# LSTM stages: ScalarE's copies of a later step's inputs placed after the tanh instead of before it

### What does this kernel compute?

```python
def step(carry, x_t):
    h, c = carry
    g = x_t @ Wih.T + h @ Whh.T + bias
    i, f, gg, o = jnp.split(g, 4, axis=-1)
    c = sigmoid(f) * c + sigmoid(i) * jnp.tanh(gg)
    h = sigmoid(o) * jnp.tanh(c)
...
for p in range(1, MAX_SKIP + 1):          # MAX_SKIP = 4
    nw = Tv // p
    wins = h[:, :nw * p, :].reshape(Bv * nw, p, Hd)
    last = _lstm_last(Wih[p - 1], Whh[p - 1], bih[p - 1], bhh[p - 1], wins)
    idx = jnp.arange(nw) * p + (p - 1)
    h = h.at[:, idx, :].set(last.reshape(Bv, nw, Hd))
```

### Which lines change?

The copies put behind a unit are issued after that unit's tanh, not between its last gate and the tanh. The copies, their sizes, their buffers and the units that they are assigned to stay as they were.

```diff
                 for s in range(PERIOD[z]):
                     for a in range(2):
                         gates(z, it, a, s)
+                        tanh_c(z, it, a, s)
                         if isinstance(it, int):
                             for later in behind[z, it, 2 * s + a]:
                                 pack(*later)
-                        tanh_c(z, it, a, s)
```

### Where does the old version spend its time?

The page is one execution under the profiler, slowest core; times in us unless marked ns, Lnnn a source line. Parts: engine busy times, 40 slices in busy tenths (PEclk is TensorE's granted clock), DMA queues, the critical chain, the costliest instruction groups (busy, mean ns, idle before and its releaser), DMA issues.

```text
span 1348.6 us, 21370 instructions
## 1 busy us (share of the span) xinstructions
PE 1112.0 (82%) x5298; PEld 738.4 (55%) x5298; DVE 1085.9 (81%) x4252; ACT 811.7 (60%) x2043; POOL 170.6 (13%) x477
## 2 busy tenths in 40 slices
PE   5888888777741656449999999999999999899997
PEld 4666676666631555428878884333333444544444
DVE  6888888888899999856895666887777777678887
ACT  2344444444541676302247668887779999897884
POOL 4333333333450000002200000000000000000000
PEclk9999999999995576659999999999999999999999
DMA  8200000000000000000000000000000000002113
GB/s 242 81 1 1 1 1 1 1 1 1 1 1 0 0 0 0 0 0 0 0 1 0 0 0 0 0 0 0 0 0 0 0 0 0 1 1 60 34 47 109
DMA packets 23039, 19.94 MB, mean 15 GB/s; under 512 B 788, under 2 KB 17848, under 8 KB 22968
## 3 DMA queue, kind: packets, MB, share of 16 engines
q1 hardware_dynamic: 22968, 19.22, 5.1%
HBM read 10.83 MB, written 8.39 MB: 14 GB/s over the span
## 4 chain that ended last, share of the span: by engine, by line
DVE 41%; PE 38%; ACT 13%; issue 7%; DVEq 1%; ACTq 0%; POOL 0%; POOLq 0%
PE bank L666 38%; DVE work L935 15%; ACT work L630 7%; DVE step_cols L935 3%; DVE step_cols L1042 2%; ACT work L638 2%; DVE work L1109 2%; ACT work L494 2%; DVE work L1111 2%; DVE work L1034 1%; DVE work L1359 1%; DVE H L1378 1%; DVE work L1365 1%; DVE work L1363 1%; DVE H L935 1%
## 5 line engine op out<-in xcount | busy, mean ns | idle before, releaser
L666 PE MATMUL bank<-work 128*128 128x1 f32 (+46 forms) x1050 | 291.3, 409 | 76.3 <-DVE work L935 52.3
L666 PEld LDWEIGHTS bank<-work 128*128 128x128 f32 x1050 | 241.1, 317 | 128.6 <-DVE work L935 114.1
L935 DVE SCALAR_TENSOR_TENSOR work<-work 128x12 f32<-128x12 f32 (+5 forms) x718 | 241.9, 366 | 79.6 <-ACT work L638 75.4
L630 ACT ACTIVATE work<-bank,bias_cols,sign_tmp 128x512 f32<-128x512 f32 (+2 forms) x364 | 248.6, 760 | 31.0 <-PE bank L666 30.6
L666 PE MATMUL bank<-work,split_weights 128*128 128x512 f16 (+2 forms) x768 | 172.4, 371 | 5.4 <-DVE work L1378 4.3
L666 PEld LDWEIGHTS bank<-work,split_weights 128*128 128x128 f16 x768 | 71.6, 98 | 94.3 <-DVE work L1378 10.3
L494 ACT COPY work<-bank 128x128 f32<-128x128 f32 (+63 forms) x127 | 27.2, 214 | 156.0 <-PE bank L666 156.0
L638 ACT ACTIVATE work<-work 128x512 f32<-128x512 f32 (+2 forms) x132 | 81.5, 622 | 51.9 <-DVE work L1365 26.9
L935 DVE SCALAR_TENSOR_TENSOR work<-work,step_cols 128x1 int32<-128x1 int32 x252 | 56.1, 223 | 51.8 <-ACT step_cols L497 47.1
L666 PE MATMUL bank<-H,split_weights 128*128 x336 | 81.3, 393 | 8.4 <-ACT work L630 6.3
L666 PE MATMUL bank<-pack_tile,split_weights 128*128 128x512 f16 x360 | 82.5, 379 | 4.5 <-ACT work L630 4.5
(11 more groups left out here) (316 smaller groups left out, 2167.2 us busy)
## 6 DMA issues: line engine op xcount, KB each, us to landing
out_dram<-X SPq DMA_DIRECT2D x32, 256.0 KB, 2.3
w<-in_L_gnn_W_dram SPq DMA_DIRECT2D x2, 64.0 KB
wg<-in_L_gnn_Wg_dram SPq DMA_DIRECT2D x2, 64.0 KB
X<-in_x_dram SPq DMA_DIRECT2D x8, 0.5 KB, 10.8
adj_s<-in_adj_dram SPq DMA_DIRECT2D x1, 64.0 KB, 1.9
bias_rows<-in_L_gnn_b_dram SPq DMA_DIRECT2D x2, 0.5 KB
bias_rows<-in_L_gnn_bg_dram SPq DMA_DIRECT2D x2, 0.5 KB
bias_rows<-in_L_gnn_bih_dram SPq DMA_DIRECT2D x1, 8.0 KB
```

The source lines that it names most:

```text
L630: A_.activation(unit(gate_slot[a][gi], z), unit(bank[4 * a + gi], z), GATE_FUNC[gi], bias=bias_cols[:, c:c + 1], scale=1.0 if p == 1 else ...
L666: return T.matmul(dst, lhsT, rhs, start=kw.get("start", True), stop=kw.get("stop", True))
L935: return D.scalar_tensor_tensor(dst, in0, scalar, in1, op0, op1)
```

### How long did it take before?

| | |
|---|---|
| median of three runs | 1351.11 us (1349.73 to 1351.22) |
| the profiled execution: own time, span | 1350.27 us, 1348.6 us |
| PE busy | 1112.0 us (82%) |
| DVE busy | 1085.9 us (81%) |
| ACT busy | 811.7 us (60%) |
| mean granted TensorE clock | 0.933 |

### What did the forecast say?

The prediction took TensorE and ScalarE as both nearly full in stage 3, with ScalarE setting the pace after the change. Its sum was 1351.1 + 9 (stage 3) + 3 (stage 5 turns) = 1363 us, range 1355.5 to 1371.

### Faster or slower?

The kernel now needs 1.3% more time.

| | before | after |
|---|---|---|
| median of four runs | 1350.61 us | 1367.62 us |
| ratio | | 1.0126 (95% interval 1.0114 to 1.0138) |
| the profiled execution: own time, span | as above | 1367.1 us, 1365.4 us |
| PE, DVE, ACT busy | as above | 1118.3, 1091.0, 813.8 us |
| mean granted TensorE clock | as above | 0.947 |

The change costs 17.0 us. The work is the same: ScalarE is busy 813.8 us where it was 811.7. To see where the time went, the next table takes the tanh of the first unit of each round as a mark (read from the timelines of both kernels) and gives the time from mark to mark, the last row up to the last tanh of all.

The account below looks back on a forecast made before the run.

Parts of the forecast that it names:

- The tanh gains almost nothing by going first: Four-gate unit, stage 3: the tanh waits another 0.23 us for VectorE after the 1.08 us copy, so moving first gains almost nothing.
- The stage-3 round, forecast 27.8 us: Stage 3: four-gate units go from 4.46 to about 5.1 us, two short ones stay near 3.7; 27.8 against 25.80 us.
- +9 forecast: Stage 3: about 2 us more per round over four and a half rounds, +9 us.
- TensorE and ScalarE nearly full: Stage-3 round before the change: of 25.80 us TensorE is busy 24.75, ScalarE 24.00, leaving ScalarE 1.80 us to spare.
- The other side: Earlier tanh lets VectorE run ahead, delayed gates still meet TensorE's pace; time stays about 1350 us; chance of same 0.10.
- The rival: Stage 3, set up for the experiments: TensorE still sets the pace, its longer wait at each round's turn costs; no chance given.
- The forecast of about 1 us for each of three turns: Stage 5, turn of a round: TensorE already waited 1.15 us for a gate; the later gate costs +3 us in all.
- The step that was short: The sum over stages: only stage 3 (+9 us) and three turns of stage 5 (+3 us) were given a cost.
- the spare time of 1.69 us: Stage 5: ScalarE idles 1.69 us before each unit's gates, claimed to be enough for the copy.

### Why was the prediction right, and where its sum was short?

The change made the kernel slower by 17.0 us, from 1350.61 to 1367.62 us (ratio 1.0126, interval 1.0114 to 1.0138). The prediction said slower, 1363 us, with a range of 1355.5 to 1371.

**The main cause.** In the kernel before, ScalarE's copy of about 1 us lay in the time in which ScalarE waited for VectorE's cell state anyway. Behind the tanh it stands ahead of the next unit's gates, VectorE waits for these (0.40 to 0.42 us at its first operation of the cell state in four of a round's six units), and ScalarE idles 0.80 us where it waited 0.23. A unit of stage 3 takes 5.03 us from tanh to tanh, not 4.46, and a round 27.69, not 25.80. With the copies cut to a twelfth and the order left changed, the rounds went back to 25.74 to 25.76 us: it is the copy's length in this place that costs. With the copies moved in stage 3 alone the kernel took 1360.25 us, 9.7 us more, of which the stage-3 rounds bear 8.9.

**"The tanh gains almost nothing by going first": right.** The tanh already waited 0.23 us for VectorE after the copy, so an earlier place in ScalarE's order could not start it earlier. One short unit of a round is an exception: there the copy itself held up the tanh, and with copies of a twelfth behind the tanh that unit fell from 3.45 to 3.14 us.

**The stage-3 round, forecast 27.8 us: right, by parts that were not.** The forecast let four units of four gates grow from 4.46 to 5.1 us. Four units of 4.46 and the short ones of 3.45 and 3.82 give 25.1 us, not the 25.80 measured before; that gap was overlooked. The unit that ends a round took 5.15 us already, since VectorE's hidden-state writes into the strided array take longer there, and it stayed at 5.14; that the forecast 5.1 suits this unit too is luck. Three units grew by 0.57 to 0.58 us and one short one by 0.19: 1.9 us per round. There were five such rounds, not four and a half, +9.5 us against +9 forecast, about 0.6 of it from a lowered clock in the fifth.

**"TensorE and ScalarE nearly full" as the bounds of the kernel before: right for TensorE by a hair, and VectorE was left out.** TensorE was busy 24.75 of a round's 25.80 us, and the chain of waits runs through 73 of its products, 15.70 us. But with 16 of a round's 114 products taken out the round still took 25.77 us, because VectorE's six operations back to back (3.80 us) and the tanh between them (0.66 us) take 4.46 us in a unit of four gates by themselves; the two limits lie 0.03 us apart. ScalarE was no such limit in the unit of four gates, since its copy fell into a wait; with the copies cut to a twelfth and put behind the tanh the round took 25.74 us, and there gates wait for TensorE again. The Trainium skill, Perfetto Trace Analysis, Identifying the Most-Contended Engine, says that matmul busy share is not a good measure of how near TensorE is to its limit. No run here measures that limit; what the runs add is that, with 96% busy, the round did not follow TensorE's work when 14% of its products were taken away. The result came out near because the new loop, gates to cell state to tanh to copy, was summed rightly whatever had set the old pace.

**The other side, that the delayed gates would still meet TensorE's pace and the time stay at about 1350 us: not so.** A stage-3 round took 27.69 us with TensorE busy 24.57, its wait at the turn of the round grew from 0.72 to 2.37 us, and in the changed kernel without the 16 products the round stayed at 27.67 us. The copy of about 1 us is too long for it; with copies of a twelfth it does happen, at 25.74 us.

**The rival, that only TensorE's later turn of the round costs: not so in stage 3, so in the later rounds of stage 5.** With the copies moved only inside the rounds, stage-3 rounds took 26.95 us, +1.15, with nothing changed at the turn; with only the turn's copies moved, 26.56 us, +0.76, where the clock stayed whole. In stage 5, the first kind cost nothing in the second, third and last round (41.53, 41.25 and 37.20 us against 41.63, 41.38 and 37.20), and the second all of it (42.85, 42.56 and 38.44). The forecast of about 1 us for each of three turns met 1.10, 1.07 and 1.26 us.

**The step that was short: what was left out of the sum.** The prediction gave stage 4 and the first round of stage 5 nothing. They cost 1.85 and 1.88 us, and the last round of stage 2, which also holds copies, about 0.7: 4.4 of the 5.0 us by which the forecast rise of 12 us fell short of the measured 17.0. In stage 4 the copies for stage 5 take 1.13 us beside short gates, and VectorE waits 0.66 to 1.19 us for a gate in units that follow such a copy. For stage 5 the spare time of 1.69 us was read in a later round, where TensorE also turns finished results back; in the first round it does not, and ScalarE had at most 0.80 us to spare before a unit's gates. With the copies moved only inside the rounds, stage 4 already took 17.96 us and that first round 38.09, so most of this too is the same loop of gates, cell state, tanh and copy inside the rounds.

### What carries over to other kernels?

A piece of work that an engine does while it waits for another costs nothing; before moving it, look at what follows in its new place, and follow the loop of waits round once, over all engines, to see whether it now lies in it. A busy share near 100% doesn't name the engine that sets the pace: sum the units of a round and see that they give the round's time, and if they don't, find the unit that is longer. Two limits can lie side by side, here 25.80 and 25.77 us, and then relieving one of them gains nothing. Spare time read in one round need not be there in another: the first round and the small stage between two large ones need a look of their own.

### What did the runs show of the hardware?

After some of TensorE's longer waits at the turn of a round, its granted clock fell. In the kernel with only the turn's copies moved, waits of 2.42 and 2.18 us in stage 3 were followed by twelve products in 4.41 and 4.22 us instead of 2.72. Slices of 1 us after the second of these waits show a granted clock of 0.50 for 3 us, the lower of its two levels (1.2 of 2.4 GHz); the two rounds took 27.72 and 27.74 us instead of 26.56. It did not happen after every such wait: in the kernel with the whole change a wait of 2.37 us in stage 3 was followed by products at full clock. There, the fall also came twice, after waits of 2.36 and 2.06 us (twelve products in 4.06 and 4.45 us). The first was in the last round of stage 3, where the copies of the last units take only 0.46 us: its gates then waited 0.45 and 0.51 us for products, and the round took 27.34 us against 26.76 in the kernel with the copies moved in stage 3 alone, where twelve products behind a wait of 2.38 us took 2.72 us. So this fall cost about 0.6 us. The second cost nothing that can be seen: the turn in stage 5 in which it fell cost 1.07 us, the ones beside it 1.10 and 1.26. Nor did a fall in the second stage-3 round of the kernel with the copies moved in stage 3 alone (4.41 us for twelve products, 27.70 us for the round, like the rounds beside it). Whether a lowered clock cost time here went by whether TensorE's products were then what the gates waited for.
